# Cross attention in five steps a unit instead of six, with projections in the iteration of the turned inputs

## The chip, the cores and the metric

The kernel runs on one core of a Trainium2 chip. The metric is device time in microseconds (us) of one execution, as the median of several runs. Besides, one execution was profiled, and all rows here come from it.

## The reference, cut to what matters

A decoder layer with x and context of 128 x 64 rows of 128 numbers: self-attention, then cross attention, then a top-2 mixture of eight experts, each with a residual and a layernorm. The change lies in the second:

```python
x = _layernorm(x + _L0_attn_ref(x, ...))
Q = x @ Wq + bq;  K = ctx @ Wk + bk;  V = ctx @ Wv + bv
x = _layernorm(x + softmax(Q @ K.T / sqrt(128)) @ V)
scores = x @ gate_w.T          # 8 experts; the two best of each row, with their weights
x = _layernorm(x + experts(x, scores))
```

All is float32. The expert part needs the rows sorted by expert, so each row of x is copied twice into a buffer in HBM (`rows`) at a place worked out from a running count of rows per expert.

## The kernel before, in words

`decoder` calls `prepare`, `self_attention`, `cross_attention`, `experts` and `combine`, one after the other. Each is a block in which every engine has a program of its own, and semaphores join them; no scheduler reorders anything. Within `cross_attention` a **unit** is 512 rows, and there are 16 units. The helper `skewed` runs `body(i, p)` on each engine for i from 0 to UNITS + LAG - 1: the first START iterations written out, the middle ones in a loop of two bodies, the last ones written out. `stage(i, n, UNITS)` gives the unit i - n, or None outside 0 to 15: in iteration i an engine works on a different unit for each step. p is the parity of i and chooses between two buffers. The order of calls inside each `body` is the order of the engine's program.

With LAG = 5 there are 21 iterations. A unit u passes through these steps (the number is the lag n):

- 0: `x_transposes`, `ctx_transposes` on TensorE (PE) turn x and the context, and `copy_xT`, `copy_cT` on ScalarE (ACT) bring them out of PSUM.
- 1: `q_products`, `kv_products` on PE, `copy_qk` on ACT, `bias_v` on VectorE (DVE).
- 2: `scores` (PE), `subtract_top` (DVE), `exponent` (ACT), `normalise` (DVE).
- 3: `p_transposes` and `outputs` (PE), `copy_pT` (ACT), the residual sum into `xres` and its moments in `layernorm_stats` (DVE), `root` (ACT), `bias_of_line` (DVE), `layernorm_apply` and `keep_x2` (ACT).
- 4: `x2_transposes` and `gate` (PE, the gate scores), with `copy_x2T` (ACT) between them; `copy_gate` (DVE).
- 5: `order_scores`, `near_scores`, `count_rows` (DVE) choose the two experts and count; `ranks` (PE) makes prefix sums of the counts; `powers_of_gap`, `fill_rows` (ACT), `mixer_weights`, `row_places` (DVE) make the rows, their weights and their places; `scatter` on GpSimd (POOL) sends the unit's rows with eight indirect DMAs.

Waits that the prediction speaks of: `scores` waits for `copy_gate` of the iteration before, because the gate scores `ps_g` and the scores `ps_s` share PSUM bank 5. `ranks` waits for `both_done`, which `count_rows` gives with `carried_b`. `fill_rows` and `mixer_weights` wait until the scatter of two units earlier has landed (`scattered`), since `row` has two buffers. In the `body` of PE:

```python
scores(w, p)                      # lag 2, L992
p_transposes(w, 1 - p)            # lag 3
x_transposes(u, p); ctx_transposes(u, p)
outputs_ready(w); q_products(u, 1 - p); outputs(w, 1 - p)
ranks(w)                          # lag 5
kv_products(u, 1 - p)
x2_transposes(w, p); gate(w)      # lag 4
```

After the 21 iterations PE turns the expert weights (L1025), ACT copies them, DVE makes tables of expert tiles, and the block ends when all are done, POOL's scatter included.

Of the kernel before, what the change touches and what calls it, by code (L numbers as in the profile page):

```python
# [701 lines left out]
def cross_attention(nc, ps, consts, dram, x_all, rows, carried, tile_row, tile_weights, w_all):  # L702
# [4 lines left out]
    TG = 4  # L707
    UNITS = T // TG
    PR = TG // 2
    W = TG * P  # L710
    LAG, START = 5, 8
    scale = 1.0 / float(np.sqrt(np.float32(D)))

    with ExitStack() as ctx:
# [52 lines left out]

        ps_xt, ps_ct, ps_q, ps_k, ps_v = (ps[:, n, :] for n in range(5))
        ps_s = ps[:, 5, 0:256].rearrange("p (t k) -> p t k", t=TG)
        ps_g = ps[:, 5, 448:480].rearrange("p (t e) -> p t e", t=TG)  # L770
        ps_r = ps[:, 0, 448:480].rearrange("p (t e) -> p t e", t=TG)
        ps_o = ps[:, 6:8, 0:256].rearrange("p h (r e) -> p r h e", r=PR)
        ps_pt = ps[:, 6, 256:512].rearrange("p (r q) -> p r q", r=PR)
# [83 lines left out]
        @block.gpsimd  # L857
        def _(pool):
            nc.gpsimd.memset(padding[:, :, 0:D + 1], 0.0).then_inc(padding_made, 1)
            nc.gpsimd.memset(padding[:, :, D + 1:], float(4 * B * S)).then_inc(padding_made, 1)  # L860

            def scatter(w, p):
                need(pool, opened, w)
                pool.wait_ge(row_x, 2 * w + 2)
                pool.wait_ge(row_id, w + 1)
                pool.wait_ge(weight_done, w + 1)
                pool.wait_ge(to_done, w + 1)

                nc.gpsimd.tensor_tensor(gate_p[0:1, :], nought[0:1, :], nought[0:1, :], ALU.add).then_inc(opened, 1)
                for t in range(TG):  # L870
                    for n in range(TOP):
                        pool.indirect_dma_start(rows, bass.IndirectOffsetOnAxis(to[p][:, t, n:n + 1], 0),  # L872
                                                row[p][:, t, n, :], None).then_inc(scattered[p], 16)

            def body(i, p):
                if (w := stage(i, 5, UNITS)) is not None:
                    scatter(w, 1 - p)

            nc.gpsimd.memset(nought[:], 0.0)
            pool.drain()  # L880
            skewed(pool, UNITS, LAG, START, body)
            for p in range(2):
                pool.wait_ge(scattered[p], 64 * UNITS)

        @block.tensor
        def _(pe):
            ident = consts["ident"]

            def x_transposes(u, p):
                pe.wait_ge(x1_done, u + 1)  # L890
                need(pe, x1T_sb, u)
                need(pe, rank_read, u - 5)
                for t in range(TG):
                    last = nc.tensor.transpose(ps_xt[:, t * P:(t + 1) * P], x1[p][:, t, :], ident[:])
                last.then_inc(xt_mm, 1)

            def ctx_transposes(u, p):
                pe.wait_ge(ctx_landed[p], 8 * (u - p) + 16)
                need(pe, cT_sb, u)
                need(pe, x2T_sb, u - 4)  # L900
                for t in range(TG):
                    last = nc.tensor.transpose(ps_ct[:, t * P:(t + 1) * P], cin[p][:, t, :], ident[:])
                last.then_inc(ct_mm, 1)
# [19 lines left out]
            def scores(w, p):  # L923
                pe.wait_ge(q_sb, w + 1)
                pe.wait_ge(k_sb, w + 1)

                need(pe, sub_done, w)
                need(pe, gate_sb, w - 2)
                for t in range(TG):
                    for b in range(BT):  # L930
                        c = slice(t * P + b * S, t * P + (b + 1) * S)
                        last = nc.tensor.matmul(ps_s[64 * b:64 * b + 64, t, :], qT[p][:, c], kT[p][:, c],
                                                start=True, stop=True)
                last.then_inc(s_mm, 1)
# [9 lines left out]
            def outputs_ready(w):  # L944


                pe.wait_ge(pt_sb, w + 1)
                pe.wait_ge(v_sb, w + 1)

            def outputs(w, p):  # L950
                for r in range(PR):
# [7 lines left out]

            def x2_transposes(w, p):  # L960
                pe.wait_ge(x2_done, w + 1)
                pe.wait_ge(cT_sb, upto(w + 5, UNITS))
                for t in range(TG):
                    last = nc.tensor.transpose(ps_ct[:, t * P:(t + 1) * P], x2[p][:, t, :], ident[:])
                last.then_inc(x2t_mm, 1)
# [1 line left out]
            def gate(w):  # L967
                pe.wait_ge(x2T_sb, w + 1)

                pe.wait_ge(sub_done, upto(w + 3, UNITS))  # L970
                need(pe, gate_sb, w)
                for t in range(TG):
                    last = nc.tensor.matmul(ps_g[:, t, :], x2T[:, t * P:(t + 1) * P], consts["gateT"][:],
# [3 lines left out]
            def ranks(w):  # L977


                pe.wait_ge(both_done, w + 1)  # L980
                pe.wait_ge(x1T_sb, upto(w + 6, UNITS))
                need(pe, rank_read, w)
                nc.tensor.matmul(ps_r, consts["ones_b"][:], carried_b[:].unsqueeze(1).to_broadcast([P, TG, E]),
                                 start=True, stop=False, skip_group_check=True)
# [5 lines left out]
                                 skip_group_check=True).then_inc(rank_mm, 1)  # L990

            def body(i, p):  # L992
                if (w := stage(i, 2, UNITS)) is not None:
                    scores(w, p)
                if (w := stage(i, 3, UNITS)) is not None:
                    p_transposes(w, 1 - p)
                if (u := stage(i, 0, UNITS)) is not None:
                    x_transposes(u, p)
                    ctx_transposes(u, p)
                if (w := stage(i, 3, UNITS)) is not None:  # L1000
                    outputs_ready(w)
                if (u := stage(i, 1, UNITS)) is not None:
                    q_products(u, 1 - p)
                if (w := stage(i, 3, UNITS)) is not None:
                    outputs(w, 1 - p)
                if (w := stage(i, 5, UNITS)) is not None:
                    ranks(w)
                if (u := stage(i, 1, UNITS)) is not None:
                    kv_products(u, 1 - p)
                if (w := stage(i, 4, UNITS)) is not None:  # L1010
                    x2_transposes(w, p)
                    gate(w)

            skewed(pe, UNITS, LAG, START, body)
            pe.wait_ge(counted, 1)
# [14 lines left out]
        def _(act):  # L1030
# [33 lines left out]
                need(act, v_mm, u - 1)  # L1064
                nc.scalar.copy(cT[p][:], ps_ct).then_inc(cT_sb, 1)

            def copy_qk(u, p):
                act.wait_ge(q_mm, u + 1)
                need(act, s_mm, u - 1)
                nc.scalar.activation(qT[p][:], ps_q, ACT.Identity, bias=consts["xbq"][:],  # L1070
                                     scale=scale).then_inc(q_sb, 1)
                act.wait_ge(k_mm, u + 1)
                nc.scalar.activation(kT[p][:], ps_k, ACT.Identity, bias=consts["xbk"][:]).then_inc(k_sb, 1)

            def exponent(w, p):
# [10 lines left out]
                need(act, gate_mm, w)  # L1086
                nc.scalar.copy(x2T[:], ps_ct).then_inc(x2T_sb, 1)

            def fill_rows(w, p):
                act.wait_ge(x2_kept, w + 1)  # L1090
                need(act, scattered[p], 64 * (w - p))
                for n in range(TOP):
                    nc.scalar.copy(row[p][:, :, n, 0:D], x_all[:, bass.ds(TG * w, TG), :]).then_inc(row_x, 1)

# [3 lines left out]
                nc.scalar.activation(powers[:], gap[:], ACT.Exp).then_inc(powers_done, 1)  # L1098

            def body(i, p):  # L1100
                if (w := stage(i, 3, UNITS)) is not None:
                    copy_pT(w)
                if (w := stage(i, 2, UNITS)) is not None:
                    exponent(w, p)
                if (u := stage(i, 0, UNITS)) is not None:
                    copy_xT(u, p)
                    copy_cT(u, p)
                if (w := stage(i, 5, UNITS)) is not None:
                    powers_of_gap(w)
                if (u := stage(i, 1, UNITS)) is not None:  # L1110
                    copy_qk(u, 1 - p)
                if (w := stage(i, 5, UNITS)) is not None:
                    fill_rows(w, 1 - p)
                if (w := stage(i, 3, UNITS)) is not None:
                    root(w, 1 - p)
                if (w := stage(i, 4, UNITS)) is not None:
                    copy_x2T(w)
                if (w := stage(i, 3, UNITS)) is not None:
                    layernorm_apply(w, 1 - p)
                    keep_x2(w, 1 - p)  # L1120
                if (u := stage(i, -1, UNITS)) is not None:
                    fetch_x1(u, 1 - p)


            act.preload_act_table_set("natural_log_exp_and_others")
# [7 lines left out]
        def _(dve):  # L1133
# [122 lines left out]
                nc.vector.tensor_tensor(to[p][:], region[:], offset[:], ALU.add).then_inc(to_done, 1)  # L1256

            def body(i, p):
                if (w := stage(i, 5, UNITS)) is not None:
                    order_scores(w)  # L1260
                if (w := stage(i, 2, UNITS)) is not None:
                    subtract_top(w, p)
                if (w := stage(i, 5, UNITS)) is not None:
                    near_scores(w)
                    count_rows(w)
                if (w := stage(i, 3, UNITS)) is not None:
                    layernorm_stats(w, 1 - p)
                    moments_out(w, 1 - p)
                if (w := stage(i, 5, UNITS)) is not None:
                    mixer_weights(w, 1 - p)  # L1270
                    row_places(w, 1 - p)
                if (w := stage(i, 3, UNITS)) is not None:
                    bias_of_line(w, 1 - p)
                if (u := stage(i, 1, UNITS)) is not None:
                    bias_v(u, 1 - p)
                if (w := stage(i, 2, UNITS)) is not None:
                    normalise(w, p)
                if (w := stage(i, 4, UNITS)) is not None:
                    copy_gate(w)

            skewed(dve, UNITS, LAG, START, body)
            dve.drain()
# [388 lines left out]
```

## Time and profile before

| | us |
|---|---|
| median of 3 runs (1172.59 to 1173.8) | 1173.74 |
| the profiled execution's own time | 1174.37 |
| its span, first to last instruction | 1172.6 |
| cross attention, from 502.9 to 731.9 of the span | 229 |
| PE busy in the span | 1024.0 (87%) |
| DVE busy | 841.5 (72%) |
| ACT busy | 760.2 (65%) |
| POOL busy | 563.8 (48%) |

Starts are counted from the span's first instruction. Rows of a timeline give start, duration, engine, line, operation, output and inputs, and in brackets how long the engine was idle before and what released it. PE runs at one of two clocks, 1.2 or 2.4 GHz; a granted clock of 0.50 is the lower of the two all the time, 1.00 the higher. "L1170" is line 1170 of the kernel before.

### The profile page before, as it was taken

The page shows a single profiled execution, that of the slowest core. Times are in us where ns is not written, and L with a number is a line of the kernel's source. Part 1 is how long each engine was busy: PE and PEld are TensorE (multiplying, and loading weights), DVE is VectorE, ACT ScalarE, POOL GpSimd, SP SyncE. Part 2 cuts the span into 40 slices and gives each one's busy share as a digit, 9 for nine tenths or more (in the row PEclk, how much of TensorE's full clock was granted, in tenths as well). Part 3 has the DMA queues.
Part 4 walks back from the last instruction along what each step waited for, and adds up shares of the span by engine and source line. Part 5 has one row for each costly group of instructions (what it writes and reads, how often), then busy time and mean ns, then how long its engine had stood idle before and what let it go on. Part 6 is the DMA issues. An engine that isn't in the chain of part 4 may idle for free. (4 is left out here: it accounts for less than half of the span.)

```text
span 1172.6 us, 29528 instructions
## 1 busy us (share of the span) xinstructions
PE 1024.0 (87%) x9223; PEld 765.4 (65%) x9223; DVE 841.5 (72%) x2225; ACT 760.2 (65%) x1432; POOL 563.8 (48%) x769
## 2 busy tenths in 40 slices
PE   2799999999999999768787844999999999999965
PEld 1355555555555555545555534999999999999921
DVE  2799999999999999426777775565656566666547
ACT  2688888888888888456766554555555555555526
POOL 2545555555555555002666676244444444444434
PEclk9799999999999999878787757899999999999988
DMA  2000000000000000042333111111111111111167
GB/s 49 10 11 10 10 10 9 9 9 9 9 9 9 9 0 1 1 135 69 92 120 99 49 51 62 47 51 46 47 46 47 45 49 45 46 47 45 35 191 242
DMA packets 70808, 55.11 MB, mean 47 GB/s; under 512 B 11206, under 2 KB 63568, under 8 KB 70752
## 3 DMA queue, kind: packets, MB, share of 16 engines
q1 hardware_dynamic: 50560, 33.13, 10.1%
q0 software_dynamic: 8416, 16.93, 4.3%
q10 hardware_dynamic: 11776, 4.36, 1.4%
q8 instruction: 28, 0.46, 0.2%
q14 instruction: 28, 0.23, 0.1%
HBM read 32.68 MB, written 22.16 MB: 47 GB/s over the span
## 5 line engine op out<-in xcount | busy, mean ns | idle before, releaser
L495 DVE SCALAR_TENSOR_TENSOR near<-ps,c_cw,near 128x512 f32<-128x512 f32 x256 | 177.3, 743 | 21.8 <-ACT near L403 21.8
L1479 DVE TENSOR_TENSOR f_hidden<-ps,f_silu 128x512 f32<-128x512 f32 x135 | 93.4, 692 | 130.1 <-ACT f_silu L1454 112.9
L1386 POOL DMA_INDIRECT results<-f_y,f_place x135 | 134.9, 999 | 33.6 <-POOL f_gate L1384 19.9
L1449 ACT COPY f_w<-w_all 128x512 f32 x135 | 83.5, 619 | 98.4 <-PE ps L1424 97.4
L271 PE MATMUL ps<-near,qT 128*64 128x512 f32 x512 | 138.1, 618 | 10.5 <-DVE near L503 10.5
L872 POOL DMA_INDIRECT rows<-row,to x128 | 124.3, 971 | 42.2 <-issue 40.7
L1410 PE MATMUL ps<-f_xT,f_w 128*128 128x128 f32 x1080 | 144.2, 277 | 0.0
L1415 PE MATMUL ps<-f_xT,f_w 128*128 128x128 f32 x1080 | 143.5, 276 | 0.0
L1424 PE MATMUL ps<-f_w,f_hidden 128*128 128x128 f32 x1080 | 142.7, 275 | 0.0
L177 POOL TENSOR_TENSOR near<-kpad,c_cw 128x1024 f32<-128x1024 f32 x64 | 121.9, 1926 | 28.8 <-ACT kpad L384 28.8
L1410 PEld LDWEIGHTS ps<-f_xT,f_w 128*128 128x128 f32 x1080 | 133.1, 194 | 0.0
L1415 PEld LDWEIGHTS ps<-f_xT,f_w 128*128 128x128 f32 x1080 | 132.3, 193 | 0.0
L1424 PEld LDWEIGHTS ps<-f_w,f_hidden 128*128 128x128 f32 x1080 | 131.2, 192 | 0.1
L1384 POOL TENSOR_TENSOR f_gate<-f_nought 1x1 f32<-1x1 f32 x135 | 24.9, 185 | 192.1 <-DVE f_y L1486 192.0
L1472 DVE COPY f_w<-w_all 128x1024 f32 x135 | 94.8, 702 | 31.4 <-issue 28.7
L271 PE MATMUL ps<-far,qT 128*64 128x384 f32 x512 | 105.2, 489 | 0.0
L403 ACT ACTIVATE near<-kpad,c_cwb,c_cw 128x512 f32<-128x512 f32 x128 | 97.4, 808 | 2.3
L1454 ACT ACTIVATE f_silu<-ps 128x512 f32<-128x512 f32 x135 | 80.6, 597 | 23.5 <-PE ps L1410 22.7
L416 ACT ACTIVATE probs<-probs 128x1024 f32<-128x1024 f32 x64 | 67.5, 1054 | 43.7 <-DVE probs L517 41.5
L421 ACT COPY probsT<-ps 128x512 f32<-128x512 f32 x128 | 73.7, 576 | 26.9 <-PE ps L283 26.8
L517 DVE TENSOR_TENSOR probs<-ps,shift 128x1024 f32<-128x1024 f32 x64 | 78.3, 1223 | 14.0 <-POOL shift L197 12.8
L294 PEld LDWEIGHTS ps<-vbd,probsT 128*64 128x64 f32 x2048 | 71.4, 140 | 22.3 <-issue 20.8
(208 smaller groups left out, 1902.1 us busy)
## 6 DMA issues: line engine op xcount, KB each, us to landing
f_row<-rows SPq DMA_DIRECT2D x135, 65.0 KB, 1.8
c_parts<-results SPq DMA_DIRECT2D x16, 512.0 KB, 5.1
w_natural<-in_L_ffn_w SPq DMA_DIRECT2D x24, 256.0 KB
x_in<-in_x SPq DMA_DIRECT2D x16, 256.0 KB, 2.8
ctx_in<-in_ctx SPq DMA_DIRECT2D x16, 256.0 KB, 3.2
out<-c_done ACTq DMA_DIRECT2D x16, 256.0 KB, 4.9
results<-f_y,f_place POOLq DMA_INDIRECT x135, 2.3
rows<-row,to POOLq DMA_INDIRECT x128
```

The source lines that it names most:

```text
L177: return nc.gpsimd.tensor_tensor(to[half][:, :, j:j + 2, :], kpad[p][:, :, t:t + S].unsqueeze(2).to_broadcast([P, NB, 2, S]), consts["cw"] ...
L271: last = nc.tensor.matmul(ps_s[s][64 * b:64 * b + 64, 0:columns], qT[p][:, (BT * s + b) * S:(BT * s + b + 1) * S], keys[half][:, BT * s + ...
L403: nc.scalar.activation(near[half][:, :, j, :], kpad[p][:, :, 0:S], ACT.Identity, bias=consts["cwb"][:, o:o + 1], scale=consts["cw"][:, o, ...
L495: nc.vector.scalar_tensor_tensor(out=near[half][:, :, j, :], in0=ps_k, scalar=consts["cw"][:, o, 1:2], in1=near[half][:, :, j, :], op0=ALU ...
L872: pool.indirect_dma_start(rows, bass.IndirectOffsetOnAxis(to[p][:, t, n:n + 1], 0), row[p][:, t, n, :], None).then_inc(scattered[p], 16)
L1386: pool.indirect_dma_start(results, bass.IndirectOffsetOnAxis(place[s][:, 0:1], 0), y[s][:], None, bounds_check=last_place, oob_is_err=Fals ...
L1410: last = nc.tensor.matmul(ps_1[p][:, cols], w13[p][:, 0, cols], xT[p][:], start=True, stop=True)
L1415: last = nc.tensor.matmul(ps_3[p][:, cols], w13[p][:, 1, cols], xT[p][:], start=True, stop=True)
L1424: last = nc.tensor.matmul(ps_y[p], hidden[p][:, cols], w2[p][:, cols], start=(f == 0), stop=(f == FC - 1))
L1449: nc.scalar.copy(w2[p][:], w_all[:, bass.ds(at + 2 * F, F)]).then_inc(w2_copied, 1)
L1472: nc.vector.tensor_copy(w13[p][:].rearrange("p m f -> p (m f)"), w_all[:, bass.ds(at, 2 * F)]).then_inc(w13_copied, 1)
L1479: nc.vector.tensor_tensor(hidden[p][:], ps_3[p], silu[p][:], ALU.mult).then_inc(hidden_done, 1)
```

## The change

LAG becomes 4 and START 6, so there are 20 iterations. On PE, `q_products` and `kv_products` take lag 0 and stand after `outputs` and `ranks`; every later step moves down by one lag. `outputs` stands ahead of `q_products`. The gate scores move to bank 7, where half of the outputs `ps_o` lies; `scores` no longer waits for `copy_gate`, `outputs_ready` does (two units earlier), and `gate` waits until DVE has read the outputs of this iteration (`res_done`). On ACT, `copy_qk` is split, `fill_rows` comes between its halves, and its wait for the scatter comes ahead of `copy_q`. DVE keeps its order.

```diff
-    LAG, START = 5, 8
+    LAG, START = 4, 6
-        ps_g = ps[:, 5, 448:480].rearrange("p (t e) -> p t e", t=TG)
+        ps_g = ps[:, 7, 448:480].rearrange("p (t e) -> p t e", t=TG)
...
             def scores(w, p):
                 need(pe, sub_done, w)
-                need(pe, gate_sb, w - 2)
...
             def outputs_ready(w):
                 pe.wait_ge(pt_sb, w + 1)
                 pe.wait_ge(v_sb, w + 1)
+                need(pe, gate_sb, w - 1)
...
             def gate(w):
-                pe.wait_ge(sub_done, upto(w + 3, UNITS))
+                pe.wait_ge(res_done, upto(w + 2, UNITS))
...
             def body(i, p):
+                u, w = stage(i, 0, UNITS), stage(i, 2, UNITS)
+                if (t := stage(i, 1, UNITS)) is not None:
+                    scores(t, 1 - p)
+                if w is not None:
+                    p_transposes(w, p)
+                if u is not None:
                     x_transposes(u, p)
+                if w is not None:
+                    outputs_ready(w)
+                if u is not None:
                     ctx_transposes(u, p)
+                if w is not None:
+                    outputs(w, p)
+                if (z := stage(i, 4, UNITS)) is not None:
+                    ranks(z)
+                if u is not None:
+                    q_products(u, p)
+                    kv_products(u, p)
+                if (y := stage(i, 3, UNITS)) is not None:
+                    x2_transposes(y, 1 - p)
+                    gate(y)
...
-            def fill_rows(w, p):
+            def rows_ready(w, p):
                 act.wait_ge(x2_kept, w + 1)
                 need(act, scattered[p], 64 * (w - p))
+            def fill_rows(w, p):
...
+                if z is not None:
+                    powers_of_gap(z)
+                    rows_ready(z, p)
+                if u is not None:
+                    copy_q(u, p)
+                if z is not None:
+                    fill_rows(z, p)
+                if u is not None:
+                    copy_k(u, p)
```

PE, one iteration in the loop, before (`ps` is PSUM; `c_xwq`, `c_xwk`, `c_xwv` are the weights of the three projections):

```order
L932 MATMUL ps<-xkT,xqT 64x64 x8
L941 MATMUL ps<-c_ident,xweights 128x128 x2
L894 MATMUL ps<-c_ident,x_1 128x128 x4
L902 MATMUL ps<-c_ident,ctx_in 128x128 x4
L908 MATMUL ps<-x1T,c_xwq 128x512
L955 MATMUL ps<-xv,xprobsT 64x128 x8
L983 MATMUL ps<-carried_b,c_ones_b 128x32
L989 MATMUL ps<-both_b,c_below_b 128x32
L913 MATMUL ps<-ctxT,c_xwk 128x512
L919 MATMUL ps<-c_xwv,ctxT 64x128 x8
L964 MATMUL ps<-c_ident,x_1 128x128 x4
L973 MATMUL ps<-c_gateT,x2T 128x8 x4
```

and the same engine and place now:

```order
L931 MATMUL ps<-xkT,xqT 64x64 x8
L940 MATMUL ps<-c_ident,xweights 128x128 x2
L894 MATMUL ps<-c_ident,x_1 128x128 x4
L902 MATMUL ps<-c_ident,ctx_in 128x128 x4
L955 MATMUL ps<-xv,xprobsT 64x128 x8
L983 MATMUL ps<-carried_b,c_ones_b 128x32
L989 MATMUL ps<-both_b,c_below_b 128x32
L908 MATMUL ps<-x1T,c_xwq 128x512
L913 MATMUL ps<-ctxT,c_xwk 128x512
L919 MATMUL ps<-c_xwv,ctxT 64x128 x8
L964 MATMUL ps<-c_ident,x_0 128x128 x4
L973 MATMUL ps<-c_gateT,x2T 128x8 x4
```

The outputs (L955) and the ranks (L983 to L989) moved ahead of the queries (L908), so that the queries now stand between the ranks and the gate scores.

ACT, in the loop, the middle of one iteration, before:

```order
L1098 ACTIVATE powers<-gap 128x64
L1070 ACTIVATE xqT<-ps,c_xbq 128x512
L1073 ACTIVATE xkT<-ps,c_xbk 128x512
L1093 COPY row<-x_all 128x4x128 x2
L1040 ACTIVATE xlog<-xveps 128x4
```

and now:

```order
L1105 ACTIVATE powers<-gap 128x64
L1071 ACTIVATE xqT<-ps,c_xbq 128x512
L1100 COPY row<-x_all 128x4x128 x2
L1077 ACTIVATE xkT<-ps,c_xbk 128x512
L1041 ACTIVATE xlog<-xveps 128x4
```

The two row copies stand where ACT waited for the keys.

## Rows read from the trace of the kernel before

**Rows 1.** Page, part 2 (40 slices): busy tenths of DMA and clock of PE.

```profile
PEclk9799999999999999878787757899999999999988
DMA  2000000000000000042333111111111111111167
```

**Rows 2.** Busy time of each engine by stretch, with granted clock.

```profile
core 0: us, PE busy (x) PEld busy (x) DVE busy (x) ACT busy (x) POOL busy (x), PEclk, DMA share, GB/s
569.32:675.23 105.91, 84.14 (x702) 57.25 (x701) 79.43 (x449) 69.97 (x159) 71.24 (x81) 0.77 0.27 84
```

**Rows 3.** Waits from 569.3 to 675.2: in total, how many, the longest.

```profile
DVE xres L1170 <- PE ps L955: 13.6, 9, 2.2
PE ps L932 <- DVE gates L1195: 12.7, 9, 1.8
POOL xgate L869 <- DVE to L1256: 10.7, 9, 2.2
PE ps L973 <- ACT x2T L1087: 8.1, 8, 1.0
```

**Rows 4.** Timeline of POOL, first operation of a unit's scatter: units 0, 1, 2, 11, 12, 15.

```profile
547.63 0.18 POOL L869 TENSOR_TENSOR xgate<-xnought 1x1 f32<-1x1 f32 x1 [44.47 <-DVE to L1256]
558.58 0.18 POOL L869 TENSOR_TENSOR xgate<-xnought 1x1 f32<-1x1 f32 x1
569.32 0.18 POOL L869 TENSOR_TENSOR xgate<-xnought 1x1 f32<-1x1 f32 x1 [0.26 <-DVE to L1256]
...
675.23 0.18 POOL L869 TENSOR_TENSOR xgate<-xnought 1x1 f32<-1x1 f32 x1 [0.68 <-DVE to L1256]
685.75 0.18 POOL L869 TENSOR_TENSOR xgate<-xnought 1x1 f32<-1x1 f32 x1
...
718.36 0.18 POOL L869 TENSOR_TENSOR xgate<-xnought 1x1 f32<-1x1 f32 x1
```

**Rows 5.** Timeline of DVE and PE in one iteration of the loop.

```profile
607.28 0.18 DVE L1195 COPY gates<-ps 128x32 f32<-128x32 f32 x1
...
611.13 0.17 DVE L1231 CAST carried_b<-carried 128x8 bf16<-128x8 f32 x1
...
612.54 0.19 PE L983 MATMUL ps<-carried_b,c_ones_b 128*128 128x32 bf16 x1
...
612.80 0.69 DVE L1170 TENSOR_TENSOR xres<-ps,x_all 128x512 f32<-128x512 f32 x1 [1.15 <-PE ps L955]
...
616.40 1.06 PE L973 MATMUL ps<-c_gateT,x2T 128*128 128x8 f32 x8 [1.01 <-ACT x2T L1087]
...
618.79 1.12 PE L932 MATMUL ps<-xkT,xqT 128*64 128x64 f32 x16 [1.33 <-DVE gates L1195]
```

**Rows 6.** Timeline of PE: queries and what follows, at the full and at the half clock; keys at half.

```profile
521.51 1.02 PE L908 MATMUL ps<-x1T,c_xwq 128*128 128x512 f32 x2
...
522.47 0.67 PE L955 MATMUL ps<-xv,xprobsT 64*64 64x128 f32 x16
...
622.03 1.92 PE L908 MATMUL ps<-x1T,c_xwq 128*128 128x512 f32 x2
623.88 1.13 PE L955 MATMUL ps<-xv,xprobsT 64*64 64x128 f32 x16
...
625.09 1.10 PE L913 MATMUL ps<-ctxT,c_xwk 128*128 128x512 f32 x2
626.13 1.09 PE L919 MATMUL ps<-c_xwv,ctxT 128*64 128x128 f32 x16
...
671.23 1.89 PE L913 MATMUL ps<-ctxT,c_xwk 128*128 128x512 f32 x2
673.05 1.09 PE L919 MATMUL ps<-c_xwv,ctxT 128*64 128x128 f32 x16
...
684.63 1.88 PE L973 MATMUL ps<-c_gateT,x2T 128*128 128x8 f32 x8 [2.31 <-ACT x2T L1087]
```

**Rows 7.** Timeline of the first iterations: scores of unit 0, and the residual sum of unit 2.

```profile
514.09 0.58 PEld L932 LDWEIGHTS ps<-xkT,xqT 128*64 128x64 f32 x16
...
543.66 0.69 DVE L1170 TENSOR_TENSOR xres<-ps,x_all 128x512 f32<-128x512 f32 x1 [1.20 <-PE ps L955]
```

More of the change, by code:

```diff
@@ L875, in body @@
             def body(i, p):
-                if (w := stage(i, 5, UNITS)) is not None:
-                    scatter(w, 1 - p)
+                if (w := stage(i, 4, UNITS)) is not None:
+                    scatter(w, p)
             nc.gpsimd.memset(nought[:], 0.0)
@@ L891, in x_transposes @@
                 need(pe, x1T_sb, u)
-                need(pe, rank_read, u - 5)
+                need(pe, rank_read, u - 4)
                 for t in range(TG):
@@ L899, in ctx_transposes @@
                 need(pe, cT_sb, u)
-                need(pe, x2T_sb, u - 4)
+                need(pe, x2T_sb, u - 3)
                 for t in range(TG):
@@ L961, in x2_transposes @@
                 pe.wait_ge(x2_done, w + 1)
-                pe.wait_ge(cT_sb, upto(w + 5, UNITS))
+                pe.wait_ge(cT_sb, upto(w + 4, UNITS))
                 for t in range(TG):
@@ L980, in ranks @@
                 pe.wait_ge(both_done, w + 1)
-                pe.wait_ge(x1T_sb, upto(w + 6, UNITS))
+                pe.wait_ge(x1T_sb, upto(w + 5, UNITS))
                 need(pe, rank_read, w)
@@ L992, in body @@
             def body(i, p):
[L993 to L997, printed above, removed]
+                u, w = stage(i, 0, UNITS), stage(i, 2, UNITS)
[4 more added lines that the diff above has]
+                if u is not None:
                     x_transposes(u, p)
+                if w is not None:
+                    outputs_ready(w)
+                if u is not None:
                     ctx_transposes(u, p)
[L1000 to L1012, printed above, removed]
+                if w is not None:
[8 more added lines that the diff above has]
+                    gate(y)
             skewed(pe, UNITS, LAG, START, body)
@@ L1065, in copy_cT, with copy_q @@
                 nc.scalar.copy(cT[p][:], ps_ct).then_inc(cT_sb, 1)
-            def copy_qk(u, p):
+            def copy_q(u, p):
                 act.wait_ge(q_mm, u + 1)
@@ L1071, in copy_qk, with copy_k @@
                                      scale=scale).then_inc(q_sb, 1)
+            def copy_k(u, p):
                 act.wait_ge(k_mm, u + 1)
+                need(act, s_mm, u - 1)
                 nc.scalar.activation(kT[p][:], ps_k, ACT.Identity, bias=consts["xbk"][:]).then_inc(k_sb, 1)
@@ L1100, in body @@
             def body(i, p):
-                if (w := stage(i, 3, UNITS)) is not None:
+                u, w, z = stage(i, 0, UNITS), stage(i, 2, UNITS), stage(i, 4, UNITS)
+                if w is not None:
                     copy_pT(w)
-                if (w := stage(i, 2, UNITS)) is not None:
-                    exponent(w, p)
-                if (u := stage(i, 0, UNITS)) is not None:
+                if (t := stage(i, 1, UNITS)) is not None:
+                    exponent(t, 1 - p)
+                if u is not None:
                     copy_xT(u, p)
                     copy_cT(u, p)
[L1108 to L1122, printed above, removed]
+                if z is not None:
[5 more added lines that the diff above has]
+                    fill_rows(z, p)
+                if u is not None:
+                    copy_k(u, p)
+                if w is not None:
+                    root(w, p)
+                if (y := stage(i, 3, UNITS)) is not None:
+                    copy_x2T(y)
+                if w is not None:
+                    layernorm_apply(w, p)
+                    keep_x2(w, p)
+                if (v := stage(i, -1, UNITS)) is not None:
+                    fetch_x1(v, 1 - p)
             act.preload_act_table_set("natural_log_exp_and_others")
@@ L1258, in body @@
             def body(i, p):
[L1259 to L1279, printed above, removed]
+                w, z = stage(i, 2, UNITS), stage(i, 4, UNITS)
+                if z is not None:
+                    order_scores(z)
+                if (t := stage(i, 1, UNITS)) is not None:
+                    subtract_top(t, 1 - p)
+                if z is not None:
+                    near_scores(z)
+                    count_rows(z)
+                if w is not None:
+                    layernorm_stats(w, p)
+                    moments_out(w, p)
+                if z is not None:
+                    mixer_weights(z, p)
+                    row_places(z, p)
+                if w is not None:
+                    bias_of_line(w, p)
+                if (u := stage(i, 0, UNITS)) is not None:
+                    bias_v(u, p)
+                if (t := stage(i, 1, UNITS)) is not None:
+                    normalise(t, 1 - p)
+                if (y := stage(i, 3, UNITS)) is not None:
+                    copy_gate(y)
             skewed(dve, UNITS, LAG, START, body)
```

## The prediction

> **What bounds the kernel now.** I read the page's slices first: cross attention lies where the clock of PE falls to 0.7 or 0.8 and DMA is light, so no transfer of the program bounds it [rows 1]. Nothing before or after it is touched. So three views of this stage decide: busy time by stretch, the waits in the stretch, and the timeline.
>
> The stage ends with POOL. Its first scatter begins at 547.63 and its last unit at 718.36; the eight indirect DMAs of that unit end the stage [rows 4]. From unit 11 (675.23) on POOL never waits for the places again, so what follows is fixed, as seen from there. What the change can move is the start of unit 0, and the 11 intervals from unit 0 to unit 11: 675.23 - 547.63 = 127.60 us, 11.60 each. The first two are 10.95 and 10.74; the nine after them take 105.91, or 11.77 each [rows 2, 4].
>
> What makes an interval 11.77? In those nine POOL waits 10.7 us in nine waits, 1.19 each: POOL alone would need **10.58**. DVE waits for the outputs 13.6 us in nine waits, 1.51 each: DVE alone would need **10.26** [rows 3]. PE is busy 84.14 of 105.91, but at a clock of 0.77, that is, 46% of the time at 1.2 GHz [rows 2]. So neither is the bound by itself; a ring is. DVE copies the gate scores, PE may then begin the scores (it waited 12.7 us for this), runs on through the queries to the outputs, DVE sums the residual, and 5.8 us later copies the next gate scores [rows 3, 5]. The ring's two edges that waste time are PE idle before the scores (12.7) and DVE idle before the sum (13.6).
>
> **The change, part by part.**
>
> *Gate scores in bank 7, and no wait ahead of the scores.* This opens the ring: PE goes straight from the gate scores to the scores. The 1.4 us of idle per iteration goes. What is late next for PE is the fetch of x on ACT, which ends its iteration. The wait put in `outputs_ready` is for a gate copy of an iteration ago: nothing. The wait in `gate` is for a residual sum which DVE begins right after the outputs: at 612.80, 3.6 us ahead of the gate scores at 616.40 [rows 5]. Nothing either, as long as the outputs stand ahead of the queries.
>
> *Outputs ahead of the queries.* The residual sum no longer waits behind the queries, 0.96 us at the full clock (521.51 to 522.47) and 1.85 at half (622.03 to 623.88) [rows 6]. With the idle above gone too, DVE should find the outputs ready and its 1.51 of waiting goes. Then DVE's own 10.26 lies below POOL's 10.58.
>
> *Queries behind the ranks.* Here the change closes a new ring. The ranks wait for the counts of DVE (`carried_b`, ended 611.30), and now queries, keys and values all stand behind them; then come the turned x2, ACT's copy, the gate scores, DVE's copy of these, and after the choice of experts the next counts. Its length from rows 5 and 6: DVE from 607.28 to 611.30 is 4.02; PE from 612.54 to the end of the gate scores, 617.46, is 4.92; the queries add 0.96; I take 0.1 for two handoffs as an estimate. Together **10.0** at the full clock. That is under POOL's 10.58, by only 0.6. At the half clock the queries cost 0.89 more (1.85 - 0.96) and the keys 0.77 more (671.23 to 673.05 is 1.82, against 625.09 to 626.13, 1.04) [rows 6]. With both at half the ring takes **11.7**.
>
> *ACT.* Row copies between queries and keys use the time in which ACT waited for the keys: the same eight or nine us of work per iteration (69.97 in 105.91, 7.8 each) [rows 2], so nothing. The wait for the scatter ahead of `copy_q` concerns the unit two back, whose DMAs ended nearly an interval ago: nothing while POOL is no more than half an interval behind.
>
> *One iteration fewer.* This is worth much less than an interval. What counts is when unit 0 reaches POOL. From the scores of unit 0 it takes three more iterations in either kernel; only what lies ahead of these scores shrinks. Before, they began at 514.09 [rows 7]. Now x, context, queries, keys and values of unit 0 run one after the other at the half clock and end near 512.7, which gains 1.4; but in the next iteration the queries of unit 1 need ACT's copy of x, which stands behind the exponent of unit 0, and that takes back about 1. I keep 0.4 to 0.5. In the iteration that hands unit 0 to POOL the residual sum waited 1.20 us for the outputs [rows 7]; that goes. Sum for the start: **1.7** us earlier, say 1.75, within 0 and 3.5.
>
> *SP and DMA.* The same loads, each behind the same transposes. Instructions are the same in number and size in all engines, but for one empty pass.
>
> **The sum.** Which ring holds? At the full clock POOL, 10.58; with the half clock on queries and keys 11.7. The clock is what no row of before settles. In the nine intervals it was at half 46% of the time. The stretch in which PE does little (gate scores of 8 columns, then waiting) came right ahead of the scores, and the half clock then lay on scores, transposes and queries. In the new order that stretch holds gate scores, scores and the small transposes, and the half clock should fall on the transposes and outputs, which have 1.5 us to spare; but in some iterations it will run on into the queries. I take half of the iterations each way: (10.58 + 11.7) / 2 = 11.1. Then 11 x 11.1 = 122.1, against 127.6: 5.5 gained, and 1.75 at the start: 7.3. The profiled execution took 1174.37, 0.63 above the median; the sum is made as a difference and taken from the median: 1173.74 - 7.3 = **1166.4**.
>
> A rule speaks against more than a hope. The Trainium skill, Perfetto Trace Analysis, section Matmul Optimizations, says that the matmul engine scales its power with utilisation, so matmuls should be issued back to back in batches. The new order adds a place where PE stops (ahead of the ranks) while it takes away one (ahead of the scores); by this rule the half clock would follow that new stop, right on the queries, and the time would be that of rival 2 below.
>
> **The rivals.**
>
> 1. POOL holds throughout: the half clock never touches queries and keys. 10.95 + 10 x 10.58 = 116.75, so 10.85 + 1.75 = 12.6 gained: 1161.1. For it: both waits of the old ring vanish and DVE has 0.3 to spare. Against: 0.6 of slack is less than one half-clock query. 25%.
>
> 2. Queries and keys at half in every iteration: 11 x 11.7 = 128.7, 1.1 lost and 1.75 gained: 1173.1, no difference. For it: the new idle ahead of the ranks. 14%.
>
> 3. PE is the bound and its work is unchanged. For it: PE is busy 84.14 of 105.91, more than any other. Against: nearly half of that is at 1.2 GHz. Then only the start gains: 1172.0. [...] 4%.
>
> 4. **Slower**: the ring ranks, queries, keys, values, gate scores runs at half for most of its length. Gate scores take 1.88 instead of 1.06 there [rows 6]: 11.7 + 0.8 = 12.5. 11 x 12.5 = 137.5, 9.9 lost, 1.75 gained: 1181.9. It decides against the change from a mean interval of 12.0. It feeds itself: a long interval makes PE stop longer ahead of the ranks. 12%.
>
> 5. The whole iteration is saved (11.8 instead of 1.75) besides POOL's pace: 12.6 + 10.0 gained, 1151. Against: unit 0 still goes through three iterations after its scores. 3%.
>
> The forecast has the remaining 42%.
>
> **How the numbers follow.** A measurement can tell about 0.2%, 2.35 us. Faster than that needs a mean interval under 11.55: forecast, rivals 1 and 5 and a little of 2: 0.72. Within: 0.16. Slower: rival 4: 0.12. The range goes from rival 1 with one us for the start (1160) to a mean interval of 11.9 (1175.5); rivals 5 and most of 4 stay out.
>
> **What the new profile would show.** First scatter near 545.9. Intervals of scatter between 10.6 and 11.7, mixed. No wait of the scores for gate copies; the wait of the residual sum for the outputs almost gone, and in its place a wait of DVE's gate copy for the gate scores, and of PE's ranks for `carried_b`. Queries at about 0.96 in short intervals and 1.85 in long ones. If DVE waits for the gate scores in every iteration by over 1 us, rival 2 or 4 holds; if POOL never waits, rival 1. A first scatter after 548 would make the start's term wrong; waits of ACT or DVE for landed scatters would mean that the row buffers bind, which I left out.

## The result and the profile after

The change takes 1156.05 us, the median of 4 runs (1153.06 to 1158.15), against 1173.16 for the kernel before beside it: a ratio of 0.9854 with the interval [0.9836, 0.9872], 17.1 us less. The prediction was 1166.4 within 1160.0 to 1175.5: the right side, but the gain is more than twice as large, and the time lies below the range. Run again later, beside 1172.69 for the kernel before, the change took 1154.95, a ratio of 0.9856 [0.984, 0.9873].

The same stretches by engine (start and end of a stretch, its length, busy us and instructions of PE, PE's weight loads, DVE, ACT, POOL; then PE's granted clock, DMA share, GB/s), from the first scatter to that of unit 11, before:

```profile
547.63:675.23 127.60, 101.80 (x861) 69.89 (x860) 96.86 (x549) 86.05 (x195) 87.29 (x99) 0.79 0.28 88
```

and of the change:

```profile
543.98:657.79 113.81, 87.90 (x893) 59.83 (x893) 98.25 (x555) 85.92 (x204) 87.88 (x100) 0.96 0.34 107
```

The eleven intervals shrank from 127.60 to 113.81, from 11.60 to **10.35** each. The clock of PE rose from 0.79 to 0.96, so its busy time fell by 14 us although somewhat more matmuls lie in the stretch. DVE and POOL were busy for about as long as before, in a shorter stretch. DVE is busy 98.25 of 113.81; the waits that the view names for it come to 2.1 us, and the rest is the short gap between two of its operations.

The scatter's first operation, of units 0, 1, 2, 3, 10, 11 and 15, and the next block's first operation, in the change's timeline of POOL (it answers to rows 4):

```profile
543.98 0.18 POOL L869 TENSOR_TENSOR xgate<-xnought 1x1 f32<-1x1 f32 x1 [41.54 <-DVE to L1267]
554.93 0.38 POOL L869 TENSOR_TENSOR xgate<-xnought 1x1 f32<-1x1 f32 x1
555.47 0.99 POOL L872 DMA_INDIRECT rows<-row,to  x1 [0.15 <-issue]
...
565.33 0.24 POOL L869 TENSOR_TENSOR xgate<-xnought 1x1 f32<-1x1 f32 x1
575.60 0.18 POOL L869 TENSOR_TENSOR xgate<-xnought 1x1 f32<-1x1 f32 x1
575.94 0.99 POOL L872 DMA_INDIRECT rows<-row,to  x1 [0.16 <-issue]
...
647.52 0.24 POOL L869 TENSOR_TENSOR xgate<-xnought 1x1 f32<-1x1 f32 x1
657.79 0.18 POOL L869 TENSOR_TENSOR xgate<-xnought 1x1 f32<-1x1 f32 x1
...
701.97 0.18 POOL L869 TENSOR_TENSOR xgate<-xnought 1x1 f32<-1x1 f32 x1
...
715.42 0.10 POOL L1402 MEMSET f_nought<- 128x1 f32 x1 [3.23 <-POOLq L714]
```

After unit 0 no first operation of a unit waits for its places any more. The stage, from its first operation on POOL (502.88 before, 502.17 now) to the next block's, went from 229.01 to 213.25, 15.8 us less: 2.9 at its start (44.75 to the first scatter before, 41.81 now), 13.8 in the eleven intervals, and about 1 given back after unit 11. The rest of the span's 18.3 us is not the change's: 0.7 lies ahead of the stage, and the blocks behind it took 440.7 before and 438.9 now, with the same code; over all profiles here they took between 438.9 and 441.1.

The waits between 543.98 and 657.79 in the change (engine and operation, what it waited for: us in total, times, the longest), which answer to rows 3:

```profile
ACT xqT L1071 <- PE ps L908: 10.6, 6, 1.8
PE ps L973 <- ACT x2T L1091: 9.7, 12, 0.9
ACT xqT L1071 <- issue: 9.0, 5, 2.5
PE ps L983 <- DVE carried_b L1242: 8.4, 9, 1.1
PE ps L894 <- ACT x L1035: 7.7, 11, 0.8
DVE xres L1181 <- issue: 0.5, 3, 0.2
DVE xres L1181 <- PE ps L955: 0.2, 1, 0.2
```

DVE's wait for the outputs, 15.4 us over the same units before, is 0.2. PE's wait ahead of the scores is gone; the ones ahead of the ranks (8.4) and for ACT's fetch of x (7.7) have come, as foretold. What did not come is a wait of DVE's gate copy for the gate scores: there is no such row.

Two iterations of the change show more. Of the eleven units in this stretch only one had its queries at the half clock. Here is PE in that iteration and in the next, at the full clock, and then DVE in both:

```profile
600.23 0.21 PE L983 MATMUL ps<-carried_b,c_ones_b 128*128 128x32 bf16 x1
...
600.39 2.05 PE L908 MATMUL ps<-x1T,c_xwq 128*128 128x512 f32 x2
602.23 1.24 PE L913 MATMUL ps<-ctxT,c_xwk 128*128 128x512 f32 x2
...
605.76 1.06 PE L973 MATMUL ps<-c_gateT,x2T 128*128 128x8 f32 x8 [0.68 <-ACT x2T L1091]
606.75 0.69 PE L931 MATMUL ps<-xkT,xqT 128*64 128x64 f32 x16
...
609.60 0.67 PE L955 MATMUL ps<-xv,xprobsT 64*64 64x128 f32 x16
611.02 0.19 PE L983 MATMUL ps<-carried_b,c_ones_b 128*128 128x32 bf16 x1 [0.76 <-DVE carried_b L1242]
...
611.16 1.10 PE L908 MATMUL ps<-x1T,c_xwq 128*128 128x512 f32 x2
```

```profile
600.59 0.69 DVE L1181 TENSOR_TENSOR xres<-ps,x_all 128x512 f32<-128x512 f32 x1 [0.22 <-PE ps L955]
...
606.97 0.18 DVE L1206 COPY gates<-ps 128x32 f32<-128x32 f32 x1
...
610.80 0.17 DVE L1242 CAST carried_b<-carried 128x8 bf16<-128x8 f32 x1
...
611.37 0.69 DVE L1181 TENSOR_TENSOR xres<-ps,x_all 128x512 f32<-128x512 f32 x1
```

In the second iteration the outputs end at 610.3, a good microsecond before DVE is free at 611.3. With the slow queries of the first iteration DVE's interval, from one residual sum to the next, is 10.78 instead of some 10.1 to 10.3. Its longest wait there is 0.60 us for ACT's root, ahead of the bias of the residual; ACT, which takes the queries before the root, had stood for them 2.52 us, against 1.74 in the next iteration. The gate copy did not wait. POOL did not wait either: it began this unit at 606.22, 1.6 us after its places were ready at 604.59.

### The profile page after: what moved, and what is told of

Read it like the earlier page. It is cut to its first block and busy times, and to the rows that moved or that the text cites. A ratio compares the mean times of both kernels' runs of the same rounds, so it can differ in the third digit from the quotient of the medians.

```text
span 1154.3 us, 29577 instructions
## 1 busy us (share of the span) xinstructions
PE 1003.5 (87%) x9223; PEld 749.9 (65%) x9223; DVE 841.7 (73%) x2225; ACT 755.8 (65%) x1432; POOL 565.6 (49%) x769
```

## The experiments

Three theories stood after the result. **Ring**: the loss was the old ring (gate copy, scores, queries, outputs, residual sum), and opening it leaves POOL and DVE at their own pace. **Steps**: the gain is the queries in the iteration of the turned x, one step fewer per unit. **Clock**: the gain is PE's higher clock. All ratios are to the kernel before, run beside them (its medians 1172.58 to 1172.69).

### Bank 7 alone

The kernel before with the other bank; the wait for the gate copy moves from the scores to the place that waits ahead of the outputs:

```diff
-        ps_g = ps[:, 5, 448:480].rearrange("p (t e) -> p t e", t=TG)
+        ps_g = ps[:, 7, 448:480].rearrange("p (t e) -> p t e", t=TG)
...
-                need(pe, gate_sb, w - 2)
...
+                need(pe, gate_sb, w - 1)
...
-                pe.wait_ge(sub_done, upto(w + 3, UNITS))
+                pe.wait_ge(res_done, upto(w + 2, UNITS))
```

> The kernel before, with only the gate scores in bank 7: the scores no longer wait for the gate copy, six steps and the queries ahead of the outputs stay. If the old ring (gate copy, scores, queries, outputs, residual sum) was the loss and opening any edge of it is enough, the outputs end at about 9.6 us after the last residual sum while the clock is full, VectorE is then the later one, and the scatter's intervals fall from 11.6 to 10.2 to 10.4: about 1160 us. If the half clock keeps lying on the queries ahead of the outputs, the outputs end at 11.7 and the time stays at 1171 to 1174. If the shorter chain of steps (queries in the iteration of the turned inputs) is what gained, no change: 1173.

1170.53, ratio 0.998 [0.9969, 0.999], half a microsecond under the second branch, and its trace is that branch's: most of the queries ahead of the outputs still run at the half clock (1.7 to 1.9 us). Its stretch from the first scatter to unit 11 and three of its waits are

```profile
546.81:672.65 125.84, 102.66 (x861) 66.32 (x860) 96.30 (x551) 84.85 (x194) 86.77 (x100) 0.78 0.28 89
```

```profile
DVE xres L1170 <- PE ps L955: 14.6, 9, 2.0
PE ps L894 <- ACT x L1034: 6.7, 10, 0.8
PE ps L940 <- DVE xweights L1163: 5.4, 10, 0.8
```

The clock stays at 0.78, and DVE waits for the outputs nearly as long as before (15.4 there). With the scores free to start, PE stops at the next steps, for the weights (5.4) and for ACT's fetch of x (6.7), 12.1 together in place of the 14.8 ahead of the scores, and the queries still stand between it and the outputs. Taking away PE's longest wait is worth 2 us.

### Outputs and ranks ahead of the queries, alone

```diff
                     x_transposes(u, p)
+                outputs_ready(w)
                     ctx_transposes(u, p)
-                outputs_ready(w)
-                    q_products(u, 1 - p)
                     outputs(w, 1 - p)
                     ranks(w)
+                    q_products(u, 1 - p)
                     kv_products(u, 1 - p)
```

> The kernel before, with only the outputs and ranks ahead of the queries (and the outputs' wait ahead of the context's transposes, as in the change); the gate scores stay in bank 5. If the old ring was the loss, it is shorter by the queries: 5.9 us to the gate copy, then 2.7 at the full clock to 4.6 at half, so 8.7 to 10.5, VectorE's own 10.2 holds, and the time is 1159 to 1162. If only the wait for the gate copy mattered, it stays near 1173. If the chain of five steps is what gained: 1173.

1162.23, ratio 0.9907 [0.9891, 0.9924]: 10.4 us from the order alone, with six steps and bank 5. Intervals to unit 11 are 10.74 on the mean. DVE's wait for the outputs falls to 2.0, and PE's ahead of the scores from 14.8 to 6.2, at a clock of 0.81, hardly above that of before:

```profile
544.33:662.52 118.19, 98.61 (x861) 68.36 (x861) 96.88 (x550) 85.78 (x197) 87.05 (x99) 0.81 0.31 96
```

So the clock theory falls as the main one: most of the gain comes at the old clock. And the first scatter is 42.3 us behind the stage's start, not 44.8: most of the earlier start is the order's as well.

### Both, with six steps

> The kernel before with both: bank 7 and the outputs and ranks ahead of the queries, but six steps. Only the five steps and ScalarE's order are missing against the change. If the old ring was the loss, intervals of 10.2 to 10.3 as in the change, and only the earlier first scatter (2.9 us) is missing: 1158 to 1160. If five steps are what gained: 1173.

1158.76, ratio 0.9888 [0.9871, 0.9904]. Intervals 10.42, clock 0.97, the first scatter 42.8 us into the stage:

```profile
544.86:659.43 114.57, 83.18 (x861) 55.85 (x861) 97.31 (x550) 83.13 (x195) 86.80 (x100) 0.97 0.32 98
```

Bank 7 is worth 3.5 us here, where it was worth 2 alone. What the five steps and ACT's order can have given is what is left to the change: 1158.76 against 1156.05 and 1154.95 in its two runs, 2.7 to 3.8 us, with the intervals of the ratios just touching for the first.

One iteration of this run also shows what the prediction's slow ring costs, with queries and keys both at the half clock:

```profile
653.78 2.06 PE L908 MATMUL ps<-x1T,c_xwq 128*128 128x512 f32 x2
655.63 1.91 PE L913 MATMUL ps<-ctxT,c_xwk 128*128 128x512 f32 x2
```

```profile
653.86 0.69 DVE L1170 TENSOR_TENSOR xres<-ps,x_all 128x512 f32<-128x512 f32 x1
...
659.66 0.16 DVE L1191 TENSOR_TENSOR xbias<-xminus,xrstd 128x4 f32<-128x4 f32 x1 [1.84 <-ACT xrstd L1042]
...
665.75 0.69 DVE L1170 TENSOR_TENSOR xres<-ps,x_all 128x512 f32<-128x512 f32 x1
```

DVE's interval is 11.89 there, against 10.06 for the one before it.

### The change with the gate scores in bank 5

The four lines of the first experiment, the other way round.

> The change with the gate scores back in bank 5 and the scores waiting for the gate copy again. If the order of outputs and queries alone opens the ring: 1156 to 1158. If both edges are needed because of the half clock: 1160 to 1168, with long intervals of the scatter where the clock is at half.

1158.04, ratio 0.987 [0.9853, 0.9886]. The first branch, though the clock is down to 0.84:

```profile
543.37:657.59 114.22, 97.06 (x870) 68.88 (x870) 97.65 (x552) 87.15 (x201) 86.86 (x100) 0.84 0.34 107
```

With the scores' wait the clock is 0.84, without it 0.96; the eleven intervals take 114.22 and 113.81. That says where the half clock is cheap, not that it is cheap everywhere. In this kernel it lay on the scores, the transposes and the outputs (up to 1.12, 1.09 and 1.13 us), while the queries took 1.10 to 1.25 and the keys 1.02 in all eleven units. The 2 us by which the median is above the change's lie within what two such runs can differ.

Against the same bank and order with six steps (1162.23), this is 4.2 us faster, and the intervals of the two ratios do not overlap. So five steps and ACT's order together are worth something here.

### The change with the queries ahead of the outputs

```diff
+                    q_products(u, p)
                     outputs(w, p)
                     ranks(z)
-                    q_products(u, p)
                     kv_products(u, p)
```

> The change with the queries ahead of the outputs again (bank 7 and five steps kept). The first four runs say that the place of the outputs is worth some 10 us: then 1165 to 1170, with VectorE waiting for the outputs again, and the first scatter 2 to 3 us later. If five steps and bank 7 together are enough: 1156 to 1158.

1174.28, ratio 1.0018 [1.0008, 1.0028]: slower than expected by 4 us, and no faster than the kernel before, with five steps, 20 iterations and bank 7 all in place. So the steps theory falls as the main one. From 546.85 to unit 11 at 675.24:

```profile
DVE xres L1182 <- PE ps L955: 18.0, 11, 2.3
PE ps L940 <- DVE xweights L1175: 8.3, 11, 1.0
```

DVE waits 1.6 us per unit for the outputs, more than the 1.4 of before; the first scatter comes 45.05 us into the stage, as before. One iteration fewer is worth nothing while the queries stand ahead of the outputs.

### One more operation on POOL in each unit

```diff
+                need(pool, slowed, w)
+                nc.gpsimd.tensor_tensor(slow_p[:], consts["eps"], consts["mhalf"], ALU.pow).then_inc(slowed, 1)
                 for t in range(TG):
```

> The change with one more operation on GpSimd ahead of each unit's eight indirect DMAs (4 powers, 1.02 us in the trace; its result is not used). If GpSimd's stream of scatters is the bound from the first unit to the last: 16 x 1.0 to 1.2, 1172 to 1175. If VectorE or TensorE sets the pace of the first 11 intervals and GpSimd only fills it: under 8 us, since some 1 us of slack per unit would take it up.

1171.39, ratio 0.9992 [0.9982, 1.0001]: 15.3 us above the change, 0.96 per unit, just under the first branch. Nearly all of the added microsecond reaches the end, from the first unit to the last; intervals are 11.34. POOL has no slack.

### One more operation on DVE in each unit

```diff
+                nc.vector.tensor_reduce(slow_v[:], consts["ident"].unsqueeze(1).to_broadcast([P, TG, P]), AX.X, ALU.max)
                 dve.wait_ge(gate_mm, w + 1)
```

> The change with one more operation on VectorE ahead of each gate copy (a maximum over 128x512, about 0.7 us; its result is not used). If VectorE has no slack (it seems busy without a gap for 10.2 us an interval, as GpSimd does): 11 or 12 intervals x 0.7, that is 1162 to 1166. If GpSimd alone is the bound and VectorE has slack: 1156 to 1158.

1162.69, ratio 0.9927 [0.991, 0.9944]: 6.6 us above the change. Intervals rise from 10.35 to 10.92, by 0.57 for an operation of about 0.7; POOL waits for the places again in nine more units, 4.2 us in all besides the first unit's wait. So DVE has little over 0.1 of slack. In the change two engines are full at once: POOL because its eight DMAs and what starts them take 10.20 where nothing delays them, DVE because it took 112.13 us for 11 intervals (the places of unit 0 at 543.64, of unit 11 at 655.77), or 10.19:

```profile
543.64 0.17 DVE L1267 TENSOR_TENSOR to<-region,offset 128x8 uint32<-128x8 f32 x1
...
655.77 0.17 DVE L1267 TENSOR_TENSOR to<-region,offset 128x8 uint32<-128x8 f32 x1
```

### ScalarE's old order in the change

The copy of the keys goes back ahead of the row copy, and the wait for the scatter goes back to the row copy.

```diff
             def fill_rows(w, p):
+                rows_ready(w, p)
...
                     powers_of_gap(z)
-                    rows_ready(z, p)
...
                     copy_q(u, p)
+                    copy_k(u, p)
...
                     fill_rows(z, p)
-                    copy_k(u, p)
...
                     root(w, p)
```

> The change with ScalarE's old order: keys ahead of the row copies, the wait for the scatter with the row copies. The prediction put this part at nothing: 1156 to 1157. If the row copies in front of the root delay the residual's bias or the turned x2: up to 1 us per interval, 1160 to 1167.

1156.91, ratio 0.9872 [0.9856, 0.9889]; no difference from the change can be told. One more unit's scatter waited for a row copy, 1.5 us, so the new order may help a little; the median does not show it. This kernel differs from the one with bank 7, the new order and six steps (1158.76) only in its five steps: 1.9 us less, with overlapping intervals, so what the steps alone are worth can't be told.

### A version meant to beat both

```diff
-                need(pool, opened, w)
+                bare = isinstance(w, int) and w >= 12
+                need(pool, opened, min(w, 12) if isinstance(w, int) else w)
...
-                nc.gpsimd.tensor_tensor(gate_p[0:1, :], ...).then_inc(opened, 1)
+                if not bare:
+                    nc.gpsimd.tensor_tensor(gate_p[0:1, :], ...).then_inc(opened, 1)
```

> The change without GpSimd's small gate operation (0.34 us from its start to the first indirect DMA) in the last four units; the DMAs themselves wait there. If the scatter stream is all that ends the stage, 4 x 0.34 = 1.4 us less than the change beside it: 1154.5 to 1155. If the end is held by something else: as the change.

> The change itself once more, on the chip and in the rounds of the run before it, so that a difference of 1 to 2 us can be read: 1155 to 1157.

1157.59, ratio 0.9874 [0.9857, 0.989], beside 1154.95 for the change itself. In the two traces the time from the first scatter to the next block is 170.21 without the operation and 171.05 with it, 0.8 less; the medians do not confirm it, and the runs of one kernel scatter by more. The expected 1.4 was too much in any case: without the small operation the next DMA still starts 0.30 us after the one before, where 0.34 had been counted as saved, so a unit took 10.09 instead of 10.20 (676.96 to 687.05 in that trace). No version here is faster than the change.

## Why the prediction was wrong, step by step

- **What bounds the kernel**: right. The experiments confirm the ring, its two idle edges, and POOL's end of the stage; the code outside the stage took as long as before, within 2.5 us of the span.
- **Gate scores in bank 7, "this opens the ring"**: true for the wait and wrong for the worth. Alone it gives 2 us, since two other waits of PE, for the weights and for the fetch of x, take most of its place.
- **Outputs ahead of the queries**: right, and the main part, 10.4 us alone, and without it the rest is worth nothing (1174.28).
- **Queries behind the ranks**: this is the step that failed, in the share of half-clock queries and keys and not in their price. The sum took half of the intervals at 11.7, with queries and keys both at the half clock. Measured are 10.35 on the mean. Of the eleven queries between the first scatter and unit 11 one ran at half (2.05 at 600.39), with the keys behind it at 1.24; the clock was at half for 8% of that time (0.96), against 42% in the same stretch before (0.79). The price itself is borne out on DVE's intervals. By the prediction's terms the ring takes 10.0 + 0.9 = 10.9 with only the queries at half, and DVE's interval was 10.78 there; with both at half it takes 11.7, and the one such interval of the run with bank 7, the new order and six steps was 11.89. The delay came through ACT's root and the bias, though, not through the gate copy as the ring had it. Of rival 4's self-feeding there is no trace in the change.
- **Why the half clock stayed away**: open in part. The prediction had it fall on the transposes and outputs but run on into the queries in half of the iterations. With bank 5 in the new order it did the first and hardly the second: none of eleven queries at half with five steps, two with six. With bank 7 in the new order it nearly vanished: 0.81 against 0.97 with six steps, 0.84 against 0.96 with five. But in the old order bank 7 changed nothing (0.79 and 0.78), and with five steps, bank 7 and the queries first the clock was 0.83. So the stop ahead of the scores is not the whole cause.
- **POOL's floor**: sized at 10.58, measured 10.20. I took the interval less its wait. But the time from the unit's first operation to its first DMA is itself shorter when POOL has not waited: 0.34 (575.60 to 575.94), against 0.85 for unit 0 (543.98 to 544.83) and 0.67 in the units of before that waited. Unit 12 of before showed no wait and was followed in the same trace by intervals of 10.20 and 10.20; that was there to be read. This is worth 0.38 x 10, or 3.8 us, and it put rival 1, whose mechanism is what happened, at 1161.1 instead of near 1157.
- **DVE's own pace**: put at 10.26, measured 10.19. Right, but I treated it as below POOL's; with POOL at 10.20 there is no room between them.
- **One iteration fewer**: right that it is not an interval. The start was put at 1.75 and measured 2.9 (in the second profile of the change 5.9, the first scatter at 540.84 with the stage's start at 502.01). Most of it is the outputs' place: with six steps and the new order it is already 2.4 and 2.0, and with five steps and the queries first it is nothing.
- **ACT's order at nothing**: holds within the measurement.
- **The sum with these sizes**: POOL's pace in place of the half-and-half takes off 5.3 us, its true floor 3.8, the start 1.2, and 1166.4 becomes 1156.1. That this is the measured 1156.05 is in part luck: the eleven intervals took 0.9 more than this floor gives, 1.0 was given back after unit 11, and the rest of the span happened to be 2.5 shorter.
- **The half clock follows the new stop** (the Trainium skill, Perfetto Trace Analysis, section Matmul Optimizations: power scales with utilisation, so issue in batches): no run here bears out my use of it. The stop ahead of the ranks, 0.9 us each in nine units, came, and the queries right behind it were at the full clock in ten of eleven units. Nor does PE's idle time as a whole say where the clock is high: it was 25.9 of 113.81 us at 0.96 and 17.2 of 114.22 at 0.84. Rival 3, the busiest engine as the bound, falls by the same rows: PE's busy time fell from 101.80 to 87.90 for the same work.

## What to carry to other kernels

Where several engines run a ring of waits, the operation that pays to move is one that stands inside the ring without belonging to it: the queries between scores and outputs. Taking away a wait at which the profile shows much idle time can be worth next to nothing while that operation stays: 2 us here, for 14.8 of idle time. A floor taken from intervals with waits in them is an upper bound; look for an interval of the same engine that had none.

## What was not expected of the hardware

- The granted clock went from 0.97 to 0.81 between two kernels (both at six steps, outputs first) that differ only in the bank of the gate scores and the waits that go with it, the scores' wait of 0.6 us above all, and the time moved by no more than 3.5 us.
- An indirect DMA starts 0.34 us after POOL's small operation in most units for which POOL did not have to wait, and 0.64 to 0.85 where it had waited. Some units without a wait in the profile lie between, up to 0.67. (The run with one more operation on POOL is left out of this.)
- In every profile here, that of before included, unit 14 takes longer than its neighbours: from its scatter to that of unit 15 it is 12.1 to 12.2 us with six steps and mostly 13.4 to 13.7 with five (688.48 to 701.97 in the change; 12.2 in the run with more on DVE, 15.2 in the one with bank 5). In the change POOL first stands for no wait that the profile shows, then two DMAs take 1.88 and 1.62 us. Its timeline:

```profile
691.65 0.97 POOL L872 DMA_INDIRECT rows<-row,to  x1 [1.84 <-issue]
...
694.19 1.88 POOL L872 DMA_INDIRECT rows<-row,to  x1 [0.30 <-issue]
...
697.64 1.62 POOL L872 DMA_INDIRECT rows<-row,to  x1 [0.30 <-issue]
```

and in its timeline of the queue of SP, where eight padding transfers run beside the long ones:

```profile
692.86 8.43 SPq L853 DMA_DIRECT2D rows<-t_padding  x8
```

The 1.84 us end ahead of the padding's row, so the padding as the profile shows it does not account for them. The cause of either was not tried.
